# Second and third attention: TensorE's products of one step in another order

## The chip, the cores and the metric

The kernel runs on one core of a Trainium2 chip. The metric is the device time of the whole program in microseconds (us). The kernel before takes 845.35 us (median of 3 runs, 844.32 to 845.65).

## The reference, cut to what matters

An activation `x` of 32 sequences x 64 tokens x 128 channels goes through four pairs of a cross-attention and a feed-forward part, each added to the residual:

```python
x = x + L0_xattn(ctx, layernorm(x));  x = x + L0_ffn(layernorm(x))
x = x + L1_xattn(layernorm(x), ctx);  x = x + L1_ffn(layernorm(x))
x = x + L2_xattn(layernorm(x), ctx);  x = x + L2_ffn(layernorm(x))
x = x + L3_xattn(layernorm(x), ctx);  x = x + L3_ffn(layernorm(x))
```

The change touches `L2_xattn` (16 heads of 8 channels, causal mask) and `L3_xattn` (16 heads of 8 channels, a window added to the scores), with what runs beside them. For one sequence both do:

```python
q, k, v = heads(x @ Wq.T + bq), heads(ctx @ Wk.T + bk), heads(ctx @ Wv.T + bv)   # 16 heads of 8
p = softmax(mask(q @ k.T / sqrt(8)))
out = merge(p @ v) @ Wo.T + bo
```

## The kernel before, in words

Numbering the attentions of the kernel 0 to 3, the second attention of the title is `attention(2, ...)` and the third is `attention(3, ...)` (function from L1941). Tokens are cut in 16 tiles of 128 (two sequences each). The work on a tile is cut in jobs, and each engine has an ordered list of pairs (job, lag). `att_steps` (L1320) and `late_order` (L2247) write out each engine's instruction order: in step s an engine does, in the order of its list, each job for tile s minus lag. Every engine runs its list in order, and waits on semaphores where a job needs another engine's result. The lists are `ATT_PE`, `ATT_ACT`, `ATT_DVE`, `ATT_POOL` (L1300 to L1303) for the second attention, and `LATE_PE` and the like (L2239 to L2244) for the third, which also carry the end of the L2 feed-forward ("f2 ...") and the L3 feed-forward ("f3 ...").

TensorE's jobs in one step, with the part of the 128 x 128 array that each addresses (rows x columns):

- `s`: four mask products (L1976, 64 x 128), then the scores, 16 instructions (L1986, 32 x 64). The first waits until VectorE has read the scores of the tile before (`spent`).
- `lnt`, `lnt0`: one transpose of a normalised tile (L639, whole array).
- `v`: values, 8 instructions (L2001, 128 x 64). Second attention only.
- `ot`, `t`, `out`: transpose of the attended tile (L2008), 8 transposes of the probabilities (L2016), the output projection, 2 instructions (L2022). All whole array.
- `av`: probabilities times values, 64 instructions (L2035, 128 x 32).
- `qk`: keys and queries (L2044, L2046), whole array.
- `f2 out` (L2438), `f2 turn` (again L639), `f3 gate` (L2516), `f3 p` (L2523): whole array.

In the second attention all of a tile's jobs overlap over 9 steps; in steps 9 to 16 every job occurs, `lnt` first occurs in step 9, `qk` last in step 17, `lnt0` last in step 16. After step 19 a written-out order takes over (`DRAIN_PE`, L1305), which `drained` (L1314) puts in the place of the tail of the list. In the third, `lnt` first occurs in step 8, `s` last in step 20, `f2 turn` last in step 18.

The eight PSUM banks are handed out per job (`ATT_BANKS` L1299, `LATE_BANKS` L2234). A job that fills a bank (`fill`, L261) waits until whoever read the fill before it in that bank is done. In the second attention `ot`, `out` and `qk` have bank 7, `v` and `av` bank 6, `t1` and `lnt0` bank 5, `t0` and `lnt` bank 4. In the third `f2 turn`, `t1` and the first half of `f3 p` have bank 7, and so has `lnt` from tile 5 on (bank 6 before that); `ot`, `out` and `av` have bank 4.

The lists that read these banks are not touched by the diff:

```python
ATT_ACT = [("lnt", 9), ("v", 5), ("ot", 7), ("t", 5), ("qk", 2), ("lnt0", 1), ("s", 4)]
ATT_DVE = [("own", 0), ("max", 4), ("tail", 8), ("add", 7), ("s", 4), ("apply", 0), ("rsum", 6), ("stats", 7), ("av", 6)]
LATE_ACT = [("qk", 4), ("ot", 7), ("t", 6), ("v", 5), ("f3 p", 0), ("f2 round", 0), ("f2 store", 3), ("s", 5), ("f3 tanh", 0), ("lnt", 8)]
```

ScalarE copies `lnt` (L649), `v` (two instructions, L2073), `ot` (L2078), `t` (two, L2084) and `qk` (L2091, L2092) out of PSUM and takes the exponential (`s`, L2097); in the third it also rounds (`f2 round`, L2448), stores the turned tile of `f2 turn` (`f2 store`, L649) and scales expert products (`f3 p`, L2546). VectorE takes the row maximum of the scores (`max`, L2110), adds `out` to the residual (`add`, L576), subtracts the maximum (`s`, L2120, which ends the use of the scores), and normalises (`rsum` L2130, `av` L2143). `out` on TensorE waits for ScalarE's copy of `ot`.

Of the kernel before, what the change touches and what calls it, by code (L numbers as in the profile page):

```python
# [148 lines left out]
def build(nc, A, out, stop=99):  # L149
    banks = Banks()  # L150
    ctx = ExitStack()
    with ctx:
# [1144 lines left out]
        END_BANKS = {("ha1A", PREV): 7, ("ha1B", PREV): 5, ("f21", PREV): 4, ("hh1", LAST): 5, ("f110", LAST): 6, ("f111", LAST): 7,  # L1297
                     ("ha1A", LAST): 5, ("ha1B", LAST): 4, ("f21", LAST): 6, ("xo", PREV): 4, ("xo", LAST): 4}
        ATT_BANKS = {"s0": 0, "s1": 1, "s2": 2, "s3": 3, "lnt": 4, "v": 6, "ot": 7, "t1": 5, "t0": 4, "out": 7, "av": 6, "qk": 7, "lnt0": 5}  # L1299
        ATT_PE = [("s", 4), ("lnt", 9), ("v", 5), ("ot", 7), ("t", 5), ("out", 7), ("av", 6), ("qk", 2), ("lnt0", 1)]  # L1300
        ATT_ACT = [("lnt", 9), ("v", 5), ("ot", 7), ("t", 5), ("qk", 2), ("lnt0", 1), ("s", 4)]
        ATT_DVE = [("own", 0), ("max", 4), ("tail", 8), ("add", 7), ("s", 4), ("apply", 0), ("rsum", 6), ("stats", 7), ("av", 6)]
        ATT_POOL = [("root", 0), ("km", 2), ("tail", 7), ("bias", 8), ("own", 1)]  # L1303
# [9 lines left out]

        def drained(order, drain):  # L1314
            rest = [x for x in drain if x[0] not in ("K", "V", "Kh", "largest")]
            at = order.index(rest[0])
            assert sorted(order[at:]) == sorted(rest), (order[at:], rest)
            return order[:at] + drain

        def att_steps(order, done=()):  # L1320

            return [x for step in range(TILES + ATT_LAST) for x in ((kind, step - lag) for kind, lag in order)
                    if 0 <= x[1] < TILES and x not in done]
# [92 lines left out]
        def whole(turn, mix, end, engine):  # L1416
# [7 lines left out]
        a2_pe, a2_act, a2_dve, a2_pool = (att_steps(order, done) for order, done in (  # L1424
            (ATT_PE, pe_order), (ATT_ACT, act_order), (ATT_DVE, dve_order), (ATT_POOL, POOL_END)))
        a2_pe, a2_act, a2_dve = drained(a2_pe, DRAIN_PE), drained(a2_act, DRAIN_ACT), drained(a2_dve, DRAIN_DVE)
        END_BANKS.update(DRAIN_BANKS)
        a2_pool = POOL_END + a2_pool
# [792 lines left out]
        def sm(name, i=0, n=None):  # L2221
# [11 lines left out]
        f2, a3, f3 = Fills(), Fills(), Fills()  # L2233
# [2 lines left out]
        G3 = ((0, 4), (4, 8), (8, 12), (12, 15), (15, TILES))  # L2236
        GATE_AT = (12, 17, 21, 23, 25)
        P_AT = (13, 14, 17, 18, 19, 20, 21, 21, 23, 23, 24, 25, 28, 31, 32, 33)
        LATE_PE = [("f3 gate", 0), ("s", 5), ("qk", 4), ("ot", 7), ("t", 6), ("out", 7), ("f3 p", 0), ("f2 out", 2), ("f2 turn", 3), ("av", 6),  # L2239
                   ("lnt", 8)]  # L2240
        LATE_ACT = [("qk", 4), ("ot", 7), ("t", 6), ("v", 5), ("f3 p", 0), ("f2 round", 0), ("f2 store", 3), ("s", 5), ("f3 tanh", 0), ("lnt", 8)]
        LATE_DVE = [("f3 top", 0), ("max", 5), ("f2 apply", 3), ("tail", 8), ("add", 7), ("s", 5), ("stats a", 7), ("f3 p", 0), ("f2 add", 2),
                    ("rsum", 6), ("stats b", 7), ("f2 stats a", 2), ("av", 6), ("f2 stats b", 2), ("f2 whole", 0), ("f3 weights", 0)]
# [3 lines left out]
        def late_order(order):  # L2247

            out = []
            for step in range(LATE_STEPS):  # L2250
                for kind, lag in order:
                    if kind in ("f3 p", "f3 pair", "f3 sum"):
                        out += [(kind, n) for n in range(TILES) if P_AT[n] == step]
                    elif kind[:3] == "f3 ":
                        out += [(kind, g) for g in range(len(G3)) if GATE_AT[g] == step]
                    elif 0 <= step - lag < TILES:
                        out += [(kind, step - lag)]
            return out

        def plan_late(order):  # L2260

            jobs, turn = [], 0
            end = order.index(("s", TILES - 1)) + 3
            for i, (kind, n) in enumerate(order):
                fills = f2 if kind[:3] == "f2 " else f3 if kind[:3] == "f3 " else a3
                for job in LATE_OUT.get(kind, (kind,)):
                    k = 6 if job == "lnt" and n < P_AT[0] - 8 else LATE_BANKS[job]
                    if i > end and kind == "f3 p":
                        k, turn = (5, 7)[turn] if turn < 2 else (0, 1, 2, 3, 5)[(turn - 2) % 5], turn + 1
                    jobs.append((fills, LATE_JOBS.get(job, job), n, k))  # L2270
            banks.plan_jobs(jobs)

        plan_late(late_order(LATE_PE))
        tail_f2 = Tail(f2, [crow[:, 1, :]])
# [360 lines left out]
        def late_pe_run(pe):  # L2635
            for kind, n in late_order(LATE_PE):
                if kind[:3] == "f2 ":
                    f2_pe(pe, kind, n)
                elif kind[:3] == "f3 ":
                    f3_pe(pe, kind, n)  # L2640
                else:
                    last_tiles["pe"](pe, kind, n)
# [172 lines left out]
```

How the kernel before makes its waits and increments, by code:

```python
        def fill(pe, plan, job, t):  # L261
            pe.wait_ge(free[plan.bank(job, t)], plan.before(job, t, 1))
# [6 lines left out]
        def filled(eng, plan, job, t):  # L270
            eng.wait_ge(full[plan.bank(job, t)], plan.before(job, t, 1))
# [1 line left out]
        def stored(eng, plan, job, t):  # L274
            eng.wait_ge(free[plan.bank(job, t)], plan.before(job, t, 2))
# [20 lines left out]
        def have(eng, *names):  # L297
            for n in names:
                eng.wait_ge(loaded[n], 16)
# [5 lines left out]
        def sp_load_be2(sp):  # L305
            sp.wait_ge(zeroed, 1)
            for q in range(3):
                for n in range(2):
                    sp.dma_start(be2[32 * q + E * n:32 * q + E * (n + 1), n, :], A["b_e2"]).then_inc(loaded_be2, 16)
            sel = A["const"][0:E, slice(CONST["sel"][0], CONST["sel"][0] + EC * P)].rearrange("e (c h k) -> e c h k", c=EC, h=2)
            masks = sel32.rearrange("e (m h k) -> e m h k", m=len(MASKS), h=2)
            for n in range(2):
                for h in range(2):
                    sp.dma_start(masks[E * n:E * (n + 1), n:6:2, h, :], sel[:, 1 - h:EC - h, h, :]).then_inc(loaded_sel, 16)
                sp.dma_start(masks[E * n:E * (n + 1), 6, n, :], sel[:, n * (EC - 1), n, :]).then_inc(loaded_sel, 16)
            for q in range(3):
                sp.dma_start(selw32[32 * q + 2 * E:32 * q + 2 * E + 2, :],
                             A["const"][0:2, CONST["selw"][0]:CONST["selw"][0] + 2 * P]).then_inc(loaded_sel, 16)
```

## Time and profile before

| | us |
|---|---|
| median of 3 runs | 845.35 |
| the profiled execution, its time | 847.62 |
| the profiled execution, its span | 845.5 |
| TensorE matmuls busy in the span | 808.1 (96%) |
| VectorE busy | 629.2 (74%) |
| ScalarE busy | 563.5 (67%) |
| GpSimd busy | 286.7 (34%) |

The second attention's steps lie from about 608 to 680 us of the span, the third's from about 721 to 822 us. Rows of the timeline give the start of a group of equal instructions, how long it was busy, the engine, the line, the operation, what it writes and reads with the shape, and its count; in brackets the idle time of the engine before it and what the profile takes to have ended it. A matmul's end is modelled and overlaps the next one, so spacing from start to start is what adds up along TensorE.

### The profile page before, as it was taken

Reading aid. Unit: us, or ns where it says so; the run is one execution under the profiler, and the core shown is the slowest. Engines: PE = TensorE matmul, PEld = TensorE weight load, DVE = VectorE, ACT = ScalarE, POOL = GpSimd, SP = SyncE. Lnnn points to the kernel's source line nnn. Section 1 sums busy time; section 2 is a strip of 40 time slices with the busy share of each in tenths; the row PEclk is TensorE's granted clock in tenths of the full one; section 3 lists DMA queues with packets and bytes.
Section 4 is the critical chain, followed back from the end, with each engine's and each line's share of the span. In section 5 each row is a group of like instructions: output and inputs, shape, how many; then the busy total and the mean of one; then the engine's idle time right before and its main releaser. Section 6 shows DMA issues by size and latency. Waiting matters only on the chain.

```text
span 845.5 us, 20299 instructions
## 1 busy us (share of the span) xinstructions
PE 808.1 (96%) x7358; PEld 565.8 (67%) x7358; DVE 629.2 (74%) x1586; ACT 563.5 (67%) x1598; POOL 286.7 (34%) x587
## 2 busy tenths in 40 slices
PE   8999999999999999899999999999899989999986
PEld 8887888999998987554444444444467665676652
DVE  5678777777777665766875967765989867899866
ACT  3666667777777776796455576456478779778744
POOL 4246444454444335200000000002147520345445
PEclk9999999999999999999999999999999999999999
DMA  8700000000000000000000000000000000000000
GB/s 336 170 3 1 1 1 2 1 2 1 1 2 2 2 1 2 1 1 0 1 0 1 1 1 0 1 0 1 1 28 3 3 3 1 3 3 3 16 15 26
DMA packets 7886, 13.54 MB, mean 16 GB/s; under 512 B 4342, under 2 KB 5100, under 8 KB 7532
## 3 DMA queue, kind: packets, MB, share of 16 engines
q1 hardware_dynamic: 7788, 12.24, 4.6%
q8 instruction: 60, 0.98, 0.5%
q14 instruction: 38, 0.31, 0.1%
HBM read 11.19 MB, written 1.05 MB: 14 GB/s over the span
## 4 chain that ended last, share of the span: by engine, by line
PE 68%; DVE 13%; ACT 8%; issue 5%; POOL 4%; DMA 1%; DVEq 0%; POOLq 0%; SPq 0%; ACTq 0%
PE psum L1561 10%; PE psum L772 7%; PE psum L812 6%; PE psum L840 6%; PE psum L755 5%; PE psum L764 3%; ACT arena L910 2%; PE psum L2016 2%; PE psum L1547 2%; PE psum L1570 2%; PE psum L2523 2%; DVE arena L2120 2%; PE psum L2401 2%; PE psum L1986 2%; PE psum L829 2%
## 5 line engine op out<-in xcount | busy, mean ns | idle before, releaser
L517 POOL TENSOR_TENSOR ve<-mv,epsv 128x1 f32<-128x1 f32 x176 | 35.7, 203 | 420.9 <-DVE mv L512 420.9
L1561 PE MATMUL psum<-arena,w1f 128*128 128x512 f32 x240 | 109.5, 592 | 0.0
L520 POOL TENSOR_TENSOR rstd<-ve,epsv 128x1 f32<-128x1 f32 x176 | 101.3, 575 | 13.8
L910 ACT ACTIVATE arena<-psum,negmax 128x128 f32<-128x128 f32 x256 | 90.6, 407 | 22.1 <-DVE negmax L1010 22.1
L1561 PEld LDWEIGHTS psum<-arena,w1f 128*128 128x128 f32 x240 | 45.5, 190 | 48.7 <-issue 44.3
L1100 POOL TENSOR_TENSOR arena<-arena,rsum 128x512 f32<-128x512 f32 x64 | 65.7, 1047 | 24.6 <-DVE rsum L1016 24.6
L1010 DVE TENSOR_REDUCE negmax<-psum 128x8 f32<-128x1024 f32 x32 | 39.2, 1225 | 32.9 <-PE psum L812 32.9
L910 ACT ACTIVATION_READ_ACCUMULATOR arena<-psum,negmax 128x1 f32 x256 | 63.3, 247 | 0.0
L755 PE MATMUL psum<-arena,sclA 128*128 128x128 f32 x512 | 62.5, 275 | 0.1
L772 PE MATMUL psum<-arena 128*128 128x512 f32 x128 | 61.5, 599 | 0.9 <-DVE arena L1005 0.6
L755 PEld LDWEIGHTS psum<-arena,sclA 128*128 128x128 f32 x512 | 59.7, 192 | 0.3 <-ACT arena L964 0.3
L840 PE MATMUL psum<-prjB,arena 128*128 128x128 f32 x512 | 59.9, 275 | 0.0
L812 PE MATMUL psum<-arena 128*128 128x128 f32 x512 | 59.9, 275 | 0.0
L812 PEld LDWEIGHTS psum<-arena 128*128 128x128 f32 x512 | 58.7, 192 | 1.6 <-issue 1.4
L840 PEld LDWEIGHTS psum<-prjB,arena 128*128 128x128 f32 x512 | 58.5, 192 | 0.2 <-issue 0.2
L526 DVE TENSOR_SCALAR yln<-x_tok,mv,rstd 128x128 f32<-128x128 f32 x128 | 50.6, 407 | 7.9 <-POOL rstd L520 7.5
L649 ACT ACTIVATE lnT<-psum 128x128 f32<-128x128 f32 x96 | 26.2, 277 | 38.2 <-PE psum L639 37.8
L999 DVE COPY arena<-psum 128x512 f32<-128x512 f32 x64 | 42.5, 677 | 6.6 <-PE psum L755 6.3
L507 DVE BATCH_NORM_STATS2 st<-x_tok 128x6 f32<-128x128 f32 x128 | 36.0, 281 | 13.6 <-DMA x_tok<-in_x_tok 5.0
L2110 DVE TENSOR_REDUCE arena<-psum 128x16 f32<-128x1024 f32 x32 | 39.2, 1225 | 6.9 <-PE psum L1986 6.5
L576 DVE TENSOR_TENSOR x_tok<-x_tok,psum 128x128 f32<-128x128 f32 x80 | 22.7, 284 | 28.8 <-PE psum L900 13.6
L2120 DVE TENSOR_TENSOR arena<-psum,arena 128x1024 f32<-128x1024 f32 x32 | 39.0, 1218 | 0.2
(375 smaller groups left out, 1970.9 us busy)
## 6 DMA issues: line engine op xcount, KB each, us to landing
w<-in_w0qk SPq DMA_DIRECT2D x2, 512.0 KB, 5.0
w<-in_w0vo SPq DMA_DIRECT2D x1, 1024.0 KB, 7.6
cT<-in_cT SPq DMA_DIRECT2D x1, 1024.0 KB, 16.2
out<-x_tok SPq DMA_DIRECT2D x4, 256.0 KB, 2.2
rows<-in_rows SPq DMA_DIRECT2D x1, 836.0 KB, 13.5
x_tok<-in_x_tok SPq DMA_DIRECT2D x1, 768.0 KB, 9.8
ctx_tok<-in_ctx_tok SPq DMA_DIRECT2D x1, 768.0 KB, 11.1
wa<-in_wa SPq DMA_DIRECT2D x1, 768.0 KB, 17.8
```

The lines of the kernel that those rows point to most:

```text
L520: pool.tensor_tensor(rstd[:, u, self.i:self.i + 1], ve[:, u, self.i:self.i + 1], epsv[:, 1:2], ALU.pow) \
L526: nc.vector.tensor_scalar(yln[:, u, self.i, :], src, mv[:, u, self.i, 0:1], rstd[:, u, self.i:self.i + 1], ALU.subtract, ALU.mult).then_in ...
L755: m = nc.tensor.matmul(ps(k, P, j * P), sclA[:, 4 * c + j, :], kvT[:, t.n % 2, :, S:P], start=True, stop=True)
L772: nc.tensor.matmul(ps(a0.bank(job, t)), kvk[:, t.n % 2, b, :], pT0[:, b, 4 * half:4 * half + 4, :], start=True, stop=True).then_inc(full[a ...
L812: m = nc.tensor.matmul(ps(a0.bank(job, t), P, j * P), q0T[:, u, b, h:h + 2, :].rearrange("p h q -> p (h q)"), kvT[:, u, b, :], start=True, ...
L840: m = nc.tensor.matmul(ps(a0.bank("out", t), D), u0T[:, u, h, :], prjB[:, h, :], start=h == 0, stop=h == H0 - 1)
L910: m = nc.scalar.activation(e0[:, b, g, :], ps(k, P, j * P), ACT.Exp, bias=negmax0[:, b, g:g + 1], accum_out=sum0[:, b, g:g + 1])
L999: nc.vector.tensor_copy(q0T[:, t.n % 2, :, 4 * c:4 * c + 4, :], ps(k).rearrange("p (h b q) -> p b h q", h=4, b=2)) \
L1010: nc.vector.tensor_reduce(negmax0[:, b, :], psum[:, 2 * b:2 * b + 2, :].rearrange("p a (g k) -> p (a g) k", g=4), AX.X, ALU.max, negate=Tr ...
L1100: pool.tensor_tensor(p0[:, b, g, :], e0[:, b, g, :], rsum0[:, b, g].unsqueeze(2).to_broadcast((P, 4, P)), ALU.mult).then_inc(a0_probs, 1)
L1561: nc.tensor.matmul(ps(k), w1("e2", j * 384 + arg * D, j * 384 + (arg + 1) * D), f1_Hm[:, n, 2 * j + i, :], start=False, stop=False)
L2120: nc.vector.tensor_tensor(e2[:, u, :, :].rearrange("p (a h) k -> p a h k", h=QUAD), psum[:, 0:4, 0:QUAD * S].rearrange("p a (h k) -> p a h ...
```

## The change

In the second attention `v` comes before `lnt` instead of behind it, and `av` comes last in the step, behind `qk` and `lnt0`, instead of ahead of them. In the third attention `lnt` and `av` change places, so that `av` comes last. `drained` now finds the start of the tail of the list by the earliest of its jobs, so that the written-out end is used as before. No product, no bank and no other engine's list is changed.

```diff
-        ATT_PE = [("s", 4), ("lnt", 9), ("v", 5), ("ot", 7), ("t", 5), ("out", 7), ("av", 6), ("qk", 2), ("lnt0", 1)]
+        ATT_PE = [("s", 4), ("v", 5), ("lnt", 9), ("ot", 7), ("t", 5), ("out", 7), ("qk", 2), ("lnt0", 1), ("av", 6)]
...
         def drained(order, drain):
             rest = [x for x in drain if x[0] not in ("K", "V", "Kh", "largest")]
-            at = order.index(rest[0])
+            at = min(order.index(x) for x in rest)
...
-        LATE_PE = [("f3 gate", 0), ("s", 5), ("qk", 4), ("ot", 7), ("t", 6), ("out", 7), ("f3 p", 0), ("f2 out", 2), ("f2 turn", 3), ("av", 6),
-                   ("lnt", 8)]
+        LATE_PE = [("f3 gate", 0), ("s", 5), ("qk", 4), ("ot", 7), ("t", 6), ("out", 7), ("f3 p", 0), ("f2 out", 2), ("f2 turn", 3),
+                   ("lnt", 8), ("av", 6)]
```

## Rows read from the trace of the kernel before

**Rows 1.** The page, part 1: busy time of each engine.

```profile
PE 808.1 (96%) x7358; PEld 565.8 (67%) x7358; DVE 629.2 (74%) x1586; ACT 563.5 (67%) x1598; POOL 286.7 (34%) x587
```

**Rows 2.** Timeline of TensorE, second attention, step 16: start, busy, engine, line.

```profile
661.64 0.39 PE L1976 MATMUL psum<-m23b,twiceb 64*128 64x256 bf16 x4
...
662.58 0.33 PE L639 MATMUL psum<-const,yln 128*128 128x128 f32 x1
662.84 0.45 PE L2001 MATMUL psum<-wa,cT 128*64 128x64 f32 x8
663.22 0.33 PE L2008 MATMUL psum<-const,arena 128*128 128x128 f32 x1
663.39 1.04 PE L2016 MATMUL psum<-const,arena 128*128 128x128 f32 x8
664.36 0.46 PE L2022 MATMUL psum<-wa,arena 128*128 128x128 f32 x2
664.75 0.74 PE L2035 MATMUL psum<-arena 128*32 128x18 f32 x64
665.42 0.49 PE L2044 MATMUL psum<-cT,wa 128*128 128x128 f32 x2
...
665.97 0.27 PE L639 MATMUL psum<-const,yln 128*128 128x128 f32 x1
666.34 0.39 PE L1976 MATMUL psum<-m23b,twiceb 64*128 64x256 bf16 x4
```

**Rows 3.** Timeline of VectorE in the same step.

```profile
664.86 0.29 DVE L576 TENSOR_TENSOR x_tok<-x_tok,psum 128x128 f32<-128x128 f32 x1 [0.36 <-POOL x_tok L620]
665.07 1.22 DVE L2120 TENSOR_TENSOR arena<-psum,arena 128x1024 f32<-128x1024 f32 x1
```

**Rows 4.** Timeline of TensorE, the first instruction of step 19.

```profile
675.73 0.39 PE L1976 MATMUL psum<-m23b,twiceb 64*128 64x256 bf16 x4 [0.85 <-DVE arena L2120]
```

**Rows 5.** Timeline of ScalarE in step 16 of the second attention.

```profile
663.10 0.29 ACT L649 ACTIVATE lnT<-psum 128x128 f32<-128x128 f32 x1
...
663.94 0.28 ACT L2078 ACTIVATE arena<-psum 128x128 f32<-128x128 f32 x1
```

**Rows 6.** Timeline of TensorE, second attention, step 7.

```profile
619.75 0.39 PE L1976 MATMUL psum<-m23b,twiceb 64*128 64x256 bf16 x4 [0.46 <-DVE arena L2120]
...
620.69 0.45 PE L2001 MATMUL psum<-wa,cT 128*64 128x64 f32 x8
```

**Rows 7.** Timeline of TensorE, third attention, ends of steps 14 and 15.

```profile
773.25 0.27 PE L639 MATMUL psum<-const,yln 128*128 128x128 f32 x1
773.45 0.74 PE L2035 MATMUL psum<-arena 128*32 128x18 f32 x64
...
774.38 0.39 PE L1976 MATMUL psum<-m23b,twiceb 64*128 64x256 bf16 x4
...
779.05 0.33 PE L639 MATMUL psum<-const,yln 128*128 128x128 f32 x1 [0.23 <-ACT lnT L649]
779.32 0.39 PE L1976 MATMUL psum<-m23b,twiceb 64*128 64x256 bf16 x4
```

**Rows 8.** Timeline of ScalarE, third attention, store of step 14's `f2 turn`.

```profile
773.55 0.28 ACT L649 ACTIVATE lnT<-psum 128x128 f32<-128x128 f32 x1
```

**Rows 9.** Timeline of ScalarE, third attention, step 19, `f3 p`.

```profile
802.49 1.15 ACT L2546 ACTIVATE w0q<-psum,w1f 128x128 f32<-128x128 f32 x4
```

**Rows 10.** Timeline of TensorE, third attention, start and end of step 20.

```profile
804.17 0.39 PE L1976 MATMUL psum<-m23b,twiceb 64*128 64x256 bf16 x4
...
808.24 0.74 PE L2035 MATMUL psum<-arena 128*32 128x18 f32 x64
810.08 0.33 PE L639 MATMUL psum<-const,yln 128*128 128x128 f32 x1 [1.10 <-DVE f0w L2602]
810.24 0.96 PE L2516 MATMUL psum<-w,lnT 128*128 128x8 f32 x8
```

**Rows 11.** Busy time by stretch: stretch, length, each engine, granted clock, DMA.

```profile
812.00:814.00 2.00, 2.00 (x8) 1.48 (x7) 1.86 (x16) 1.19 (x2) 0.37 (x1) 0.50 0.01 4
```

## The prediction

> **What bounds the kernel now.** The page's first part comes first: matmuls fill 96% of the span [rows 1]. But their ends are modelled and overlap, so that share doesn't tell whether TensorE is late or merely waits. I therefore read TensorE's timeline of one full step of the second attention from start to start: masks at 661.64 us, `lnt` 662.58, `v` 662.84, `ot` 663.22, `t` 663.39, `out` 664.36, `av` 664.75, `qk` 665.42, `lnt0` 665.97, next masks 666.34 [rows 2]. A step is 4.70 us. Two of its pieces matter: masks to `out` 2.72, and `out` to the next masks 1.98.
>
> VectorE's timeline explains the second piece. It takes `out` at 664.86, 0.04 after its modelled end at 664.82 (the row names a GpSimd addition as the releaser, but the one that the code waits for here belongs to a job six steps earlier). The addition ends at 665.15, and the subtraction that frees the scores at 666.29 [rows 3]. TensorE's masks start 0.05 later. That TensorE's other work isn't the bound in this piece is seen where `qk` and `lnt0` have run out: masks at 666.34 and at 675.73, two steps later, are again 9.39 = 2 x 4.70 apart, with 0.85 us idle before the latter [rows 2, 4]. So a full step has about 0.1 us of slack on TensorE in that piece, and `av` has a free place there.
>
> ScalarE's timeline explains the first piece. It stores `lnt` from 663.10, then `v` in two instructions, then copies `ot` from 663.94 to 664.22 [rows 5]; `out` starts 0.14 later [rows 2]. So ScalarE's in-order list, `lnt`, `v`, `ot`, already sets `out`.
>
> **The change, part by part: second attention.** *What it removes.* `lnt` next to `ot` saves one change of the array's tiling per step in steps 9 to 19; `av` last, followed by the masks, saves one in steps 6 to 17; in the third attention it is one in 10 steps. That is 33. `lnt` to `t` takes 0.81 us now; with the new order it is 0.38 (`v` to a whole-array job) + 0.17 (first whole-array job to the next) + 0.12 (the spacing of the eight transposes, 0.97/8) = 0.67 [rows 2]. That is 0.14 a step, if nothing else holds `out` back.
>
> *What it adds, 1: ScalarE meets `v` and `lnt` in the wrong order.* Its list still takes `lnt` first, and TensorE now makes it last. `v` goes to the masks + 0.94, where `lnt` stood (in step 7, without `lnt`, `v` also comes 0.94 after the masks [rows 6]). `lnt` follows at + 0.94 + 0.38 = 1.32, ends 0.33 later, and ScalarE takes it 0.04 after that, at 1.69; now it is at 663.10 - 661.64 = 1.46. From that store to the end of the `ot` copy it is 1.12 [rows 5], and 0.14 more to `out`: masks + 2.95 instead of 2.72 [rows 2]. So 0.23 is lost and the 0.14 is never seen. Queued behind `lnt` on ScalarE are `v`, `ot` and `t`; TensorE's `out` waits for `ot`, and VectorE for `out`.
>
> *What it adds, 2: `qk` waits for VectorE's addition.* `out` and `qk` share bank 7, and `av` stood between them. Now `qk` may start only when the addition has read `out`: 0.79 after `out` started [rows 2, 3], + 0.05 for the semaphore. Then `qk` to `lnt0` 0.55, `lnt0` to `av` 0.20 (as from `f2 turn` to `av`, 773.25 to 773.45 [rows 7]), `av` to what follows 0.67 [rows 2]: masks at `out` + 2.26 instead of 1.98, 0.28 later. VectorE's subtraction, done at `out` + 1.93, is no longer what the masks wait for.
>
> A full step becomes 2.95 + 2.26 = 5.21 against 4.70, + 0.51. Eight such steps (9 to 16): 4.1. Steps 7 and 8 have no `lnt` and pay only the second item, 2 x 0.28 = 0.6. Step 17 has no `lnt0` (0.11): 0.4. Steps 18 and 19 have no `qk`; their `av` lies beside VectorE's work, and they pay the first item, 2 x 0.23 = 0.5. Step 6 has no `out` and idles 0.46 before the next masks [rows 6], which covers its `av`: 0. **Second attention: + 5.6.**
>
> What I cost at nothing: `v` in bank 6 must wait for VectorE to have read the `av` of the step before, which now ends close to the masks. I take it as just in time; without that cover it is up to 0.1 in each of 13 steps. `lnt` shares bank 4 with `t0`, whose four transposes start some 0.7 after it; ScalarE's store covers that by a few hundredths. The DMAs and the queues of SP and GpSimd hold no moved instruction.
>
> **Third attention.** Steps 8 to 12: `lnt` has bank 6 and the next `qk` waits for ScalarE's store, which comes after the exponential whichever place `lnt` has on TensorE: 0. From step 13 on `lnt` has bank 7, as `f2 turn` directly ahead of it has. Until now `av` covered the store in between. Step 14: `f2 turn` starts at 773.25, ScalarE stores it from 773.55 to 773.83 [rows 7, 8]; `lnt` can then start at about 773.89, `av` 0.20 later, the masks 0.67 after that: 774.76 instead of 774.38, + 0.38. Steps 13, 14, 17 and 18 are alike: 1.5. In step 15 `lnt` already waits for that store, at 779.05 [rows 7]; `av` now follows it instead of lying ahead: 779.05 + 0.20 + 0.67 = 779.92 against 779.32, + 0.60. Step 16 ends in a wait of the `f3 gate` that covers it: 0. Step 19 has `f3 p` in bank 7, which ScalarE frees at 803.64 [rows 9]: masks at 803.64 + 0.06 + 0.20 + 0.67 = 804.57 against 804.17, + 0.40 [rows 10]. Step 20: `lnt` waits until 810.08 for VectorE's `f3 p`, and `av`, which ran at 808.24, is now queued behind it: gate at 810.08 + 0.87 = 810.95 instead of 810.24, + 0.71 [rows 10]. **Third attention: + 3.2.**
>
> The sum, 5.6 + 3.2 = 8.8, is made in the profiled execution, which took 847.62 with a span of 845.5. That is 2.3 above the median of the runs. I apply the difference to the median: 845.35 + 8.8 = 854.1, rounded to **854**.
>
> Not seen in the trace of before is how the clock reacts. It was at 0.50 of full speed, the 1.2 GHz level, between 812 and 814 [rows 11], behind the idle stretch ahead of `lnt` at 810.08. Products there take twice as long, so those 2 us hold 1 us of loss. Bounds: the dip vanishes, - 1; a second one like it, + 1. I take 0, as idle time before and behind `av` merely change places.
>
> **A rule that favours the change.** In the rows, going on in one tiling costs 0.12 per instruction, and a change 0.2 to 0.26 [rows 2, 7]. The Trainium skill, page TensorEngine Tiling (Array Packing), section Key Properties, says that changing the tiling mode drains TensorE; the rows agree. By that rule alone, an estimate, 33 changes fewer at some 0.1 each would give about - 3 us. It is the first rival's case.
>
> **Rivals.**
>
> *Only the drains count (faster).* The new waits would have to be hidden. It gives 11 x 0.14 = 1.5 in the second attention (its other saved change lies beside VectorE's subtraction, which ends at `out` + 1.93 all the same) and 0.14 in each of the five third-attention steps 13, 14, 17, 18 and 19, where TensorE is late: 0.7. So 845.35 - 2.2 = 843.1. For it: TensorE's 96%. Against it: both bank waits follow from the bank lists, and ScalarE's order was left alone. It decides if `qk` starts within about 0.5 us of `out`, as the masks then meet the subtraction's end again. Chance 0.07.
>
> *ScalarE has room, the banks don't.* If the copy of `ot` has slack that I don't see, the first item is 0 and the saved 0.14 counts: steps 9 to 16 cost 0.28 - 0.14 = 0.14, 1.1 together; with 0.6 for steps 7 and 8, 0.03 for step 17, - 0.3 for steps 18 and 19, and 3.2, it is + 4.6: 850. For it: ScalarE is busy only 67% [rows 1]. Against: the gap of 0.14 from copy to `out` [rows 2, 5] shows none. Chance 0.12.
>
> *VectorE falls behind too.* `av` ends later against the masks, so VectorE's `rsum` and all behind it slide; if the row maximum then starts late in every step by the 0.1 to 0.2 that I cost at nothing, 25 steps give 2.5 to 5 more: 857 to 859. Chance 0.1.
>
> *Gains and waits cancel.* The size of both new waits would have to be a quarter of mine. Chance 0.04.
>
> **How the numbers follow.** My forecast as summed has 0.67, centre 854, own range 850.5 to 857 (clock, and 0.1 per step either way in the second attention). A change of 0.2% (1.7 us) is what a measurement of this kernel can tell. The slower cases (forecast, ScalarE with room, VectorE behind) make 0.89, faster 0.07, same 0.04. The range that leaves out no more than 2 in 10 takes in the second rival and the lower half of the third: 849 to 858.
>
> **What would show it.** Right: masks about 5.2 us apart in the second attention's full steps; `qk` about 0.84 after `out`, idle before it until VectorE L576; ScalarE idle before its store of `lnt` (L649), which starts 1.7 after the masks; `out` 2.95 after the masks; in the third, `lnt` 0.6 after `f2 turn`, released by ScalarE L649, and `av` behind the 810.08 wait. Wrong: masks 4.7 apart or less; `qk` right behind `out`; `out` earlier than 2.72 after the masks.

## The result and the profile after

The changed kernel takes **856.26 us** (median of 4 runs, 855.14 to 859.63), the kernel before 845.14 on the same occasion (4 runs, 844.32 to 845.65). The medians lie 11.1 us apart; the ratio reported with the runs is 1.014, 95% interval 1.0123 to 1.0157, so the change makes the kernel slower. The forecast was 854, range 849 to 858. The profiled execution of the changed kernel took 855.14 with a span of 853.0, 7.5 more than the profiled span of before.

The page's first part, to be held against [rows 1]: every engine has as much work as before, and TensorE's share falls because the span grew.

```profile
PE 806.3 (95%) x7358; PEld 564.5 (66%) x7358; DVE 631.0 (74%) x1586; ACT 562.8 (66%) x1598; POOL 287.0 (34%) x587
```

Where the 7.5 us lie shows in the busy time by stretch, cut at five events that both kernels have: the masks of step 6 of the second attention; the first product of the L2 feed-forward, behind that attention; the first masks of the third attention; its last masks (step 20); the gate behind them; the end. Columns: stretch, length, each engine's busy time, granted clock, DMA share, GB/s. First before, then after:

```profile
615.84:695.59 79.75, 74.24 (x1725) 53.14 (x1725) 65.89 (x168) 59.78 (x150) 42.97 (x92) 1.00 0.04 10
695.59:721.69 26.10, 23.85 (x164) 14.19 (x165) 18.12 (x42) 23.79 (x36) 2.59 (x6) 0.96 0.00 1
721.69:804.17 82.48, 78.74 (x1555) 56.32 (x1555) 75.60 (x236) 64.72 (x160) 35.84 (x79) 0.99 0.02 6
804.17:810.24 6.07, 4.97 (x101) 3.00 (x101) 5.13 (x16) 4.53 (x12) 2.88 (x6) 1.00 0.01 4
810.24:845.50 35.26, 26.11 (x152) 14.35 (x151) 21.80 (x105) 14.57 (x51) 19.46 (x37) 0.91 0.06 23
```

```profile
615.56:700.31 84.75, 73.96 (x1726) 52.45 (x1725) 66.80 (x168) 59.91 (x150) 43.32 (x92) 1.00 0.03 9
700.31:725.49 25.18, 22.93 (x163) 13.34 (x164) 18.19 (x42) 23.76 (x36) 2.33 (x6) 1.00 0.00 1
725.49:810.70 85.21, 78.03 (x1555) 56.09 (x1555) 76.82 (x236) 65.11 (x161) 36.35 (x80) 1.00 0.02 6
810.70:817.62 6.92, 5.10 (x107) 3.05 (x100) 4.72 (x12) 4.36 (x12) 2.62 (x5) 1.00 0.01 4
817.62:853.00 35.38, 26.04 (x159) 14.77 (x151) 22.08 (x107) 14.14 (x50) 19.43 (x37) 0.90 0.06 24
```

The second attention grew by 5.0, the third by 2.7 + 0.85 up to the gate. Between them before is 0.9 *longer*, because its profiled execution spent some us around 720 at half clock (0.96 and 0.99 in the two rows). In other profiles of kernels with the old third attention that stretch is clean, and the third row is 82.0 instead of 82.48. So what the change itself did is 5.0 + 3.2 + 0.85 = 9.05 us.

TensorE's timeline of the changed kernel: a full step of the second attention, to be held against [rows 2]; the ends of steps 14 and 15 of the third, against [rows 7]; and step 20, against [rows 10].

```profile
660.54 0.39 PE L1976 MATMUL psum<-m23b,twiceb 64*128 64x256 bf16 x4
...
661.54 0.45 PE L2001 MATMUL psum<-wa,cT 128*64 128x64 f32 x8
661.92 0.33 PE L639 MATMUL psum<-const,yln 128*128 128x128 f32 x1
...
662.20 1.08 PE L2016 MATMUL psum<-const,arena 128*128 128x128 f32 x8
663.47 0.46 PE L2022 MATMUL psum<-wa,arena 128*128 128x128 f32 x2 [0.20 <-ACT arena L2078]
664.31 0.49 PE L2044 MATMUL psum<-cT,wa 128*128 128x128 f32 x2 [0.38 <-DVE x_tok L576]
...
665.06 0.74 PE L2035 MATMUL psum<-arena 128*32 128x18 f32 x64
665.73 0.39 PE L1976 MATMUL psum<-m23b,twiceb 64*128 64x256 bf16 x4
...
777.26 0.27 PE L639 MATMUL psum<-const,yln 128*128 128x128 f32 x1
777.90 0.33 PE L639 MATMUL psum<-const,yln 128*128 128x128 f32 x1 [0.37 <-ACT lnT L649]
778.16 0.74 PE L2035 MATMUL psum<-arena 128*32 128x18 f32 x64
778.84 0.39 PE L1976 MATMUL psum<-m23b,twiceb 64*128 64x256 bf16 x4
...
783.50 0.33 PE L639 MATMUL psum<-const,yln 128*128 128x128 f32 x1 [0.90 <-ACT lnT L649]
...
784.44 0.39 PE L1976 MATMUL psum<-m23b,twiceb 64*128 64x256 bf16 x4
...
816.61 0.33 PE L639 MATMUL psum<-const,yln 128*128 128x128 f32 x1 [1.82 <-DVE f0w L2602]
816.87 0.83 PE L2035 MATMUL psum<-arena 128*32 128x18 f32 x64
817.62 1.22 PE L2516 MATMUL psum<-w,lnT 128*128 128x8 f32 x8
```

All the waits that were forecast stand in the brackets: `out` waits for ScalarE's copy of `ot` (L2078), `qk` for VectorE's addition (L576), `lnt` of the third attention for ScalarE's store of `f2 turn` (L649). The step is 665.73 - 660.54 = 5.19: masks to `out` 2.93, `out` to `qk` 0.84, `out` to masks 2.26. Seven of the eight full steps (9 to 16) take 5.18 or 5.19; step 11 takes 5.53, because VectorE stands idle for 0.21 ahead of L507 there (the profile names no releaser, only "issue") and so reads `av` late, for which `v` waits. The timelines of VectorE and ScalarE in that step, against [rows 3] and [rows 5]:

```profile
663.97 0.29 DVE L576 TENSOR_TENSOR x_tok<-x_tok,psum 128x128 f32<-128x128 f32 x1 [0.59 <-PE psum L2022]
664.17 1.22 DVE L2120 TENSOR_TENSOR arena<-psum,arena 128x1024 f32<-128x1024 f32 x1
...
662.29 0.28 ACT L649 ACTIVATE lnT<-psum 128x128 f32<-128x128 f32 x1 [0.68 <-PE psum L639]
...
663.05 0.28 ACT L2078 ACTIVATE arena<-psum 128x128 f32<-128x128 f32 x1
```

ScalarE, which waited for nothing here before, is idle 0.68 ahead of `lnt`, with `v` and `ot` queued behind it. VectorE's subtraction starts at 664.17 as early against `out` as before, but the masks come 0.34 after its end instead of 0.05: it no longer sets them.

### The profile page after: what moved, and what is told of

It is laid out like the page before. It is cut to its first block, busy times and chain, and to the rows that moved or that the text cites. A ratio compares the mean times of both kernels' runs of the same rounds, so it can differ in the third digit from the quotient of the medians.

```text
span 853.0 us, 20299 instructions
## 1 busy us (share of the span) xinstructions
PE 806.3 (95%) x7358; PEld 564.5 (66%) x7358; DVE 631.0 (74%) x1586; ACT 562.8 (66%) x1598; POOL 287.0 (34%) x587
## 4 chain that ended last, share of the span: by engine, by line
PE 69%; DVE 13%; ACT 9%; issue 5%; POOL 3%; DMA 0%; DVEq 0%; POOLq 0%; SPq 0%; ACTq 0%
PE psum L1561 10%; PE psum L772 6%; PE psum L812 6%; PE psum L840 5%; PE psum L755 5%; PE psum L764 3%; ACT arena L910 2%; PE psum L1547 2%; PE psum L1570 2%; PE psum L1986 2%; PE psum L2016 2%; PE psum L2035 2%; PE psum L639 2%; PE psum L2401 2%; PE psum L2523 2%
## 5 line engine op out<-in xcount | busy, mean ns | idle before, releaser
L526 DVE TENSOR_SCALAR yln<-x_tok,mv,rstd 128x128 f32<-128x128 f32 x128 | 50.9, 409 | 8.0 <-POOL rstd L520 7.5
L649 ACT ACTIVATE lnT<-psum 128x128 f32<-128x128 f32 x96 | 26.1, 277 | 44.6 <-PE psum L639 44.2
L507 DVE BATCH_NORM_STATS2 st<-x_tok 128x6 f32<-128x128 f32 x128 | 36.0, 282 | 13.6 <-DMA x_tok<-in_x_tok 4.8
L576 DVE TENSOR_TENSOR x_tok<-x_tok,psum 128x128 f32<-128x128 f32 x80 | 22.6, 283 | 30.9 <-PE psum L900 13.6
L639 PE MATMUL psum<-const,yln 128*128 128x128 f32 x112 | 31.1, 288 | 9.2 <-DVE yln L526 3.8
## 6 DMA issues: line engine op xcount, KB each, us to landing
ctx_tok<-in_ctx_tok SPq DMA_DIRECT2D x1, 768.0 KB, 11.1
```

Of the source, the lines that this page charges most:

```text
L526: nc.vector.tensor_scalar(yln[:, u, self.i, :], src, mv[:, u, self.i, 0:1], rstd[:, u, self.i:self.i + 1], ALU.subtract, ALU.mult).then_in ...
L639: nc.tensor.transpose(ps(k, P), yln[:, t.n % 2, norm.i, :], ident).then_inc(full[k], 1)
```

## The experiments

Each kernel is the one before with the edit shown; times are medians beside runs of the kernel before on the same chip; ratios with 95% intervals are those reported with the runs, which are not exactly the ratios of the medians. All of them also have the change's line in `drained`.

**The two halves.** *second_only*: the change's `ATT_PE` alone. *third_only*: its `LATE_PE` alone.

> Edit: the second attention's new order alone; the third keeps the order of before. Theory (two new waits, ScalarE's order and the bank of `qk`): masks 5.18 us apart in steps 9 to 16 as in the changed kernel, 5.0 to 5.6 us slower than before in all: 850 to 851. Rival (the loss comes mainly from the third attention, or from the clock): within 2 us of before.

> Edit: the third attention's new order alone. Theory (`lnt` waits for the store of `f2 turn`, and in step 20 `av` waits behind `lnt`): the second attention's masks stay 4.70 apart, in the third `lnt` follows `f2 turn` by 0.64 in steps 13, 14, 17 and 18; 3.2 to 3.6 us slower than before, 848 to 849. Rival (the saved change of tiling pays for the wait): within 1 us of before.

second_only took 850.76 against 844.77, ratio 1.0073 (1.0051 to 1.0095), + 6.0; third_only 850.21, ratio 1.0058 (1.0038 to 1.0078), + 5.4. The halves add up: 6.0 + 5.4 = 11.4 against 11.1 for the whole. The first is as expected. The second is 1 to 2 us over its expectation, though its interval (848.0 to 851.4) takes in part of what was expected. In its trace the third attention is as long as in the changed kernel (85.22 and 6.92), but the stretch behind it holds more time at half clock:

```profile
814.00:816.00 2.00, 2.00 (x54) 1.97 (x51) 0.59 (x3) 0.02 (x1) 1.03 (x3) 0.60 0.03 8
816.00:818.00 2.00, 2.00 (x11) 2.00 (x11) 1.55 (x16) 0.81 (x2) 0.87 (x2) 0.50 0.00 0
818.00:820.00 2.00, 2.00 (x6) 1.18 (x5) 1.32 (x7) 0.66 (x2) 0.00 (x0) 0.50 0.01 4
820.00:822.00 2.00, 2.00 (x5) 0.80 (x3) 0.23 (x1) 1.14 (x4) 0.33 (x1) 0.70 0.00 0
```

Those 8 us lose 2 x (0.40 + 0.50 + 0.50 + 0.30) = 3.4, and from the gate to the end this profile takes 37.01 us, against 35.38 in the changed kernel's.

**One item at a time in the second attention.** *av_only*: the old order with `av` last. *v_only*: `v` ahead of `lnt`, `av` at its old place. *v_act*: as v_only, and ScalarE takes `v` ahead of `lnt` too.

```diff
 av_only
+        ATT_PE = [("s", 4), ("lnt", 9), ("v", 5), ("ot", 7), ("t", 5), ("out", 7), ("qk", 2), ("lnt0", 1), ("av", 6)]
 v_only
+        ATT_PE = [("s", 4), ("v", 5), ("lnt", 9), ("ot", 7), ("t", 5), ("out", 7), ("av", 6), ("qk", 2), ("lnt0", 1)]
 v_act, as v_only and
+        ATT_ACT = [("v", 5), ("lnt", 9), ("ot", 7), ("t", 5), ("qk", 2), ("lnt0", 1), ("s", 4)]
```

> Edit: in the second attention only `av` goes last; `lnt` stays ahead of `v`; third as before. Theory: `out` stays 2.72 after the masks, `qk` waits for VectorE's addition, the next masks come 2.26 after `out` instead of 1.98: 4.98 a step, 11 steps with `out` and `qk`: 3 us slower, 848. Rival (`av` late for VectorE is what costs, so that this edit carries the whole loss of the second attention): 5 us slower, 850.

> Edit: in the second attention only `v` goes ahead of `lnt`; `av` stays ahead of `qk`; third as before. Theory: ScalarE gets `lnt` 1.69 after the masks instead of 1.46, `out` comes 2.95 after them instead of 2.72, and the rest of the step stays 1.98: 4.93 a step, 11 steps: 2.5 us slower, 847.6. Rival (ScalarE has room, one change of tiling less): `out` 2.58 after the masks, 1.5 us faster, 843.6.

> As v_only (v ahead of lnt in the second attention, av at its old place), and ScalarE's list takes v ahead of lnt too. Theory (the prediction's first item): v_only's steps of 4.885 us instead of 4.70 came from ScalarE, which waited for lnt with v, ot and t queued behind it. In TensorE's new order v is done at masks + 1.39; two copies of 0.6 together, lnt 0.24 later, the copy of ot ends at masks + 2.5 and no longer sets out; the second four transposes of t share bank 4 with lnt and wait for its store until about masks + 2.28, so out comes at masks + 2.72 to 2.77: 4.70 to 4.77 a step, 844.5 to 845.5 us. Rival: out is late because TensorE's own chain is longer with v first; then out stays at masks + 2.9 and the time at about 846.2 as for v_only.

av_only took 848.96 against 844.77, ratio 1.0049 (1.0032 to 1.0066). TensorE's timeline has the second item alone:

```profile
650.78 0.39 PE L1976 MATMUL psum<-m23b,twiceb 64*128 64x256 bf16 x4
...
653.50 0.46 PE L2022 MATMUL psum<-wa,arena 128*128 128x128 f32 x2
654.34 0.49 PE L2044 MATMUL psum<-cT,wa 128*128 128x128 f32 x2 [0.38 <-DVE x_tok L576]
...
655.77 0.39 PE L1976 MATMUL psum<-m23b,twiceb 64*128 64x256 bf16 x4
```

Masks to `out` 2.72 as before, `out` to masks 2.27: + 0.29 a step, forecast 0.28. Its second attention, cut as above, is 82.72 us, 3.0 over before as expected, though the medians are 4.2 apart. v_only took 846.22, ratio 1.0019 (1.0005 to 1.0033): 1.4 us slower, where 2.5 was expected. It has the first item alone: `out` 2.91 after the masks, again released by L2078, the masks 1.98 behind it, 4.88 a step instead of the 4.93 expected; and behind step 19 it is 0.4 shorter than before. v_act took 844.76 against 844.91, ratio 0.9996 (0.9983 to 1.0008): with ScalarE's list turned round too, no loss is measured any more. Its step is still 4.80, because the wait that v_act's expectation named is there: the second four transposes wait for the store of `lnt`, which has their bank, and the eight take 1.43 us instead of 1.08:

```profile
653.95 1.43 PE L2016 MATMUL psum<-const,arena 128*128 128x128 f32 x8
655.22 0.39 PE L2022 MATMUL psum<-wa,arena 128*128 128x128 f32 x2
```

So `out` is no earlier than in v_only (655.22 - 652.32 = 2.90), and the rival of that expectation has the step's first piece right, for another reason. But the masks follow 1.90 after `out` instead of 1.98, and the stretch of the second attention as cut above is 80.24 us, against 79.75 for before and 81.03 for v_only. That ScalarE's order is one cause is shown by L2078 no longer standing in `out`'s bracket; what it costs by itself isn't shown, as the bank's wait covers it.

**Freeing `qk` of the addition.** *second_banks*: the change's second attention, with the banks of `qk` and `lnt0` exchanged. *av_banks*: av_only with that exchange.

```diff
-        "out": 7, "av": 6, "qk": 7, "lnt0": 5}
+        "out": 7, "av": 6, "qk": 5, "lnt0": 7}
```

> Edit: the second attention's new order (third as before), and the banks of `qk` and `lnt0` exchanged (`qk` 5, `lnt0` 7), so that VectorE's addition stands behind `lnt0` and no longer ahead of `qk`. Theory (two separate waits): `qk` starts about 0.4 after `out`, the next masks come 1.98 after `out` again, while `out` stays 2.92 after the masks: 4.90 a step. The stretch to the feed-forward falls from 5.0 us over before to about 1.3, as with `v` moved alone; 846. Rival (the step is bound by `av` ending late, or by the sum of TensorE's work): 5.0 us stay.

> Edit: in the second attention only `av` goes last (`lnt` ahead of `v`, third as before), and `qk` and `lnt0` exchange banks. Theory: neither new wait is left; ScalarE gets `qk` 0.6 earlier and starts on `lnt` as soon as it is made, so that `out` comes about 0.1 earlier: 4.60 a step against 4.70 of before, 1 us faster, 844. Rival (without the waits the saved change of tiling counts in full): 0.2 to 0.3 a step, 2 to 3 us faster. Rival (another wait takes over): slower than before.

Both expectations fell: 854.54 against 844.42, ratio 1.0116 (1.0098 to 1.0134), and 851.25, ratio 1.0078 (1.0061 to 1.0096). Each is slower than the same kernel *without* the exchange. The wait itself was gone: `qk` comes 0.40 after `out`, the masks 1.97. But a step of av_banks is 5.27, and of second_banks 5.68. The timeline of av_banks over VectorE, GpSimd and TensorE behind one subtraction:

```profile
645.49 1.14 DVE L526 TENSOR_SCALAR yln<-x_tok,mv,rstd 128x128 f32<-128x128 f32 x1
645.50 1.04 POOL L2159 TENSOR_TENSOR arena<-arena 128x512 f32<-128x512 f32 x1 [1.10 <-ACT arena L2092]
...
647.08 0.27 DVE L2143 TENSOR_TENSOR arena<-psum,arena 128x128 f32<-128x128 f32 x1
...
647.40 0.28 PE L2001 MATMUL psum<-wa,cT 128*64 128x64 f32 x2 [0.50 <-DVE arena L2143]
```

An earlier `qk` lets GpSimd multiply the keys (L2159) earlier, in the very moment in which VectorE starts `apply`, a normalising product (L526). (The expectations below call L2159 an addition; the code multiplies.) That product takes 1.14 us here and ends 0.09 after GpSimd's instruction; then come the reciprocal, the reading of `av` (L2143), and only then `v`, which shares bank 6 with `av`.

**Moving the product out of the way.** *av_banks_apply*: av_banks, with `apply` at the end of VectorE's step. *second_all*: the change's second attention with the exchanged banks, this `apply`, and v_act's ScalarE list.

```diff
-        ATT_DVE = [("own", 0), ("max", 4), ("tail", 8), ("add", 7), ("s", 4), ("apply", 0), ("rsum", 6), ("stats", 7), ("av", 6)]
+        ATT_DVE = [("own", 0), ("max", 4), ("tail", 8), ("add", 7), ("s", 4), ("rsum", 6), ("stats", 7), ("av", 6), ("apply", 0)]
```

> As av_banks (only av moved to the end of the step, banks of qk and lnt0 exchanged), and VectorE takes the tile's own normalising product (job apply, L526) at the end of its step instead of directly behind the subtraction. Theory: in av_banks the step of 5.27 us came from that product, which lasted 1.14 us beside GpSimd's addition L2159 instead of 0.34, and held back rsum, the read of av (L2143) and with it v, which shares bank 6 with av. With the product out of GpSimd's way, L2130 starts within 0.2 us of the masks, v is no longer held up, out comes 2.72 after the masks and the masks 1.98 after out: 4.70 us a step as before, 11 steps x 0.57 less than av_banks, 844 to 846 us. Rival: v waits for the read of av because av itself is last on TensorE, whatever VectorE does beside it; then the step stays at 5.2 or more and the time at about 851.

> The whole new order of the second attention (v ahead of lnt, av last; the third as before) with every wait mended that I know of: ScalarE takes v ahead of lnt, qk and lnt0 exchange banks, VectorE's apply goes to the end of its step. Theory: both added waits go, the step is 4.70 to 4.8 us (out at masks + 2.7 to 2.8, masks 1.98 behind it, by VectorE's subtraction), 844 to 846 us: two changes of tiling fewer a step bring nothing, as TensorE's chain is not what ends either piece. What can spoil it: v is now the first product behind the masks and needs VectorE's read of av, which ends some 0.9 after the masks: up to 0.1 a step more, 847. Rival (the changes of tiling are worth their time once the waits are gone): 4.5 us a step, 842 to 843.

845.33 against 844.91, ratio 1.0009 (0.9996 to 1.0021), and 844.53, ratio 0.9998 (0.9987 to 1.0008): both level with before. Moving one product of VectorE, with TensorE's order untouched, gave back some 6 of the 6.8 us that av_banks had lost; its step is 4.70. The duration of L526 in nanoseconds (min/median/max) over the second attention of av_banks, then of av_banks_apply (L526 runs in two jobs; it is `apply` that meets L2159):

```profile
L526 DVE TENSOR_SCALAR yln<-x_tok,mv,rstd x17: 336/577/1139, 627.8 to 669.5; 128x128 f32<-128x128 f32 x17
```

```profile
L526 DVE TENSOR_SCALAR yln<-x_tok,mv,rstd x17: 335/337/360, 628.9 to 668.2; 128x128 f32<-128x128 f32 x17
```

second_all holds the change's whole order at 4.765 a step. Two changes of tiling fewer in each step bring nothing by themselves: masks to `out` is set by the store of `lnt`, for which the second four transposes wait 0.17, the rest by VectorE's subtraction.

```profile
649.75 0.66 PE L2016 MATMUL psum<-const,arena 128*128 128x128 f32 x4 [0.17 <-ACT lnT L649]
```

**Taking VectorE out of it.** *av_sub_first*: av_banks_apply, and VectorE subtracts before it adds; `lnt0` moves to bank 4.

```diff
+        ... "qk": 5, "lnt0": 4}
+        ATT_DVE = [("own", 0), ("max", 4), ("tail", 8), ("s", 4), ("add", 7), ("rsum", 6), ("stats", 7), ("av", 6), ("apply", 0)]
```

> As av_banks_apply, where the step was 4.70 us with av last, and VectorE's subtraction (L2120) still set the masks 1.98 after out; now VectorE's list takes the subtraction ahead of the addition of out (L576), and lnt0 has bank 4, which t0 has left by then, in place of bank 7, which would now wait for the later addition. Theory: with two bank waits and GpSimd's collision gone, only the subtraction hides what the saved change of tiling is worth. It now ends some 0.5 earlier, TensorE's own chain sets the step: out at masks + 2.72, av at out + 1.15, masks 0.67 behind it, 4.55 a step, 0.15 less in some 10 steps and a little more in steps 18 and 19: 842.5 to 843.5 us, 1.4 to 2.4 below before. Rival: another link of VectorE's ring (row maximum, rsum, the delayed addition) takes the subtraction's place and the step stays at 4.65 to 4.7, 844.5 to 845.

844.08 against 845.64, ratio 0.9983 (0.997 to 0.9997): **1.6 us faster than before**, by an interval that just excludes 1, and the only kernel of the study that beats it. The second attention's stretch is 77.46 us instead of 79.75. That stretch starts behind step 5, which takes 8.45 us here instead of 7.73: `lnt0` now has bank 4, and the next job that fills this bank (L1609) waits 0.64 for its store. From the first masks on, the trace up to the L2 feed-forward is 1.57 shorter than before, about as much as the medians. TensorE's timeline:

```profile
651.52 0.39 PE L1976 MATMUL psum<-m23b,twiceb 64*128 64x256 bf16 x4
...
654.24 0.46 PE L2022 MATMUL psum<-wa,arena 128*128 128x128 f32 x2
...
655.38 0.86 PE L2035 MATMUL psum<-arena 128*32 128x18 f32 x64
656.18 0.39 PE L1976 MATMUL psum<-m23b,twiceb 64*128 64x256 bf16 x4
```

No bracket is left in this step: TensorE waits for nothing that the profile shows. This step is 4.66, the others around it 4.54 (in this one a row of `av` is 0.12 longer), as expected. So the saved change of tiling is worth at most 0.16 a step, and only where it is TensorE's chain that ends last. Before's order of TensorE with VectorE's subtraction ahead of the addition was not run, so how much of the 0.16, and of the 1.6 us, is the tiling and how much VectorE's new order stays open.

**The third attention.** *third_early*: its new order up to step 18, the old one from step 19. *third_turn4*: its new order, with `f2 turn` in bank 4.

```diff
 third_early
+        LATE_PE_END = LATE_PE[:-2] + [LATE_PE[-1], LATE_PE[-2]]
-                for kind, lag in order:
+                for kind, lag in (LATE_PE_END if order is LATE_PE and step >= 19 else order):
 third_turn4
-        "f2 turn": 7, "lnt": 7, "av": 4
+        "f2 turn": 4, "lnt": 7, "av": 4
```

> Edit: the third attention's new order up to step 18, from step 19 on the order of before (`av` ahead of `lnt`); second as before. Theory: steps 19 and 20 lose their 0.44 and 0.85 of delay, and the idle time of TensorE ahead of `lnt` in step 20 is as before, and with it the number of stretches at half clock behind it: 2.7 us slower than before, 847.5. Rival (the clock has nothing to do with the order of step 20): 4.1 of the 5.4 us stay, 849.

> Edit: the third attention's new order (second as before), and `f2 turn` fills bank 4 instead of 7, so that `lnt` need not wait for ScalarE's store of it; `av`, in bank 4, does. Theory (the shared bank makes the wait): `lnt` starts 0.11 after `f2 turn`, `av` 0.65 after it, the masks 1.32 after it instead of 1.57 now and 1.13 before: 0.25 less in each of steps 13, 14, 17 and 18, 1 to 1.3 us faster than with the third attention's new order alone. Rival (what costs is that `av` ends later for VectorE, whatever TensorE waits for): no difference.

third_early took 847.56 against 844.42, ratio 1.0032 (1.0017 to 1.0046), as expected. In the traces steps 19 and 20 are 1.3 us of the change's loss; the medians of third_only and third_early, each against its own runs of before, lie 2.3 apart. third_turn4 took 852.47, ratio 1.0101 (1.008 to 1.0122), and its expectation fell. `lnt` does start right behind `f2 turn`, and steps 13 to 18 are shorter than third_only's by 0.14 to 0.69 each. But `av` has bank 4 itself, which I had overlooked:

```profile
746.86 0.74 PE L2035 MATMUL psum<-arena 128*32 128x18 f32 x64 [0.80 <-ACT lnT L649]
```

In steps 6 to 10, where `f2 turn` was harmless, `av` now waits 0.8 for its store, and the step is 5.34 instead of 4.15 to 4.85.

## Why the prediction was right, point by point

**Item 1, ScalarE's order.** Forecast `out` at masks + 2.95; measured 2.93, and 2.91 with this item alone (v_only). Two small errors cancel: `v` starts 0.06 later than forecast (the cover for its bank that I took as just in time is gone by that much), and from `lnt`'s store to the end of the copy it is 1.04 instead of 1.12. ScalarE's list is one of two causes: the wait for `lnt`'s store in bank 4, which I cost at nothing, alone makes `out` come at 2.90 (v_act).

**Item 2, `qk` behind the addition.** Forecast `qk` at `out` + 0.84 and masks at `out` + 2.26; measured 0.84 and 2.26, and 2.27 alone (av_only).

**The second attention's sum.** Forecast + 5.6, measured + 5.0. The full steps take 5.19, forecast 5.21; steps 9 to 16 add 4.15, forecast 4.1 (0.49 in a usual step; the odd step 11 of the changed kernel, 5.53, and an odd step 12 of before, 4.81, make up the rest); step 17 0.39, step 18 0.20. Steps 7 and 8 cost 0.41 and 0.30 instead of 0.28 each. What was mis-sized is the end: from step 19 on I had + 0.23, and it came to - 0.45. In before, `av` of tile 14 has a pause of 0.86 us in its middle, which the changed kernel doesn't have; no run settles why.

**The third attention's sum.** Forecast + 3.2, measured + 4.05. The places were right: steps 13, 14, 17, 18 and 19 lose 0.44 each (forecast 0.38 and 0.40), step 15 0.66 (0.60), step 16 0.09 (0), step 20 0.85 (0.71). The common 0.06 is the spacing from `lnt` to `av`, which I took from `f2 turn` to `av` as 0.20; behind `lnt` it is 0.26 (777.90 to 778.16). Steps 8 and 9 gain 0.08 each, which I take for the saved change of tiling (step 10 gains nothing). Unforeseen is step 11, + 0.43, where the gate's job, which begins with extra products (L268), waits for VectorE. The changed kernel's timeline there:

```profile
754.67 1.06 DVE L526 TENSOR_SCALAR yln<-x_tok,mv,rstd 128x128 f32<-128x128 f32 x2
...
755.20 0.45 POOL L620 TENSOR_TENSOR x_tok<-x_tok,crow 128x128 f32<-128x128 f32 x1 [0.63 <-DVE yln L526]
...
757.66 0.68 PE L268 MATMUL psum<-const 128*128 128x128 f32 x4 [0.56 <-DVE x_tok L578]
```

The two products take 1.06 instead of 0.68 in before, and end 0.08 after a GpSimd addition beside them: the look of av_banks' collision, on another pair of lines. third_only, third_early and third_turn4 have the same 1.06, av_only has 0.68. It wasn't tried by itself.

That the two sums together, 9.05 measured against 8.8, come out so close is partly luck: the second attention is 0.6 below its forecast and the third 0.85 above it, and neither the end of the one nor step 11 of the other was on my list.

**The clock, costed at 0 with bounds of 1 either way.** This is the term that was mis-sized, and it is the main reason why the median is 2 us over the forecast. The changed kernel's profile at half clock, behind the wait of 1.82 us ahead of `lnt` in step 20, to be held against [rows 11]:

```profile
818.00:820.00 2.00, 2.00 (x13) 2.00 (x13) 1.39 (x15) 0.28 (x1) 1.72 (x4) 0.59 0.04 8
820.00:822.00 2.00, 2.00 (x9) 1.55 (x8) 1.82 (x11) 1.19 (x2) 0.17 (x1) 0.55 0.01 4
```

That is a loss of 2 x (0.41 + 0.45) = 1.7. Before loses as much in its profile, where I read 1 out of [rows 11]: the 2 us on either side of that row have a granted clock of 0.88 and 0.77, so the stretch I looked at was cut too short. The length of the stretch from the gate behind step 20 to the end agrees: 33.6 to 33.7 us in the six profiles without such a loss, 35.2 to 35.4 in the seven with one (before and the changed kernel among them), 37.0 in third_only.

As both profiles have one, it is no part of the 9.05. But it comes and goes from run to run. The four runs of the changed kernel have spans of 853.0, 853.3, 854.9 and 857.6 at mean granted clocks of 0.996, 0.996, 0.994 and 0.991. Among the 76 runs of before that were taken beside the experiments, the median span is 843.8 at a clock of 0.996 (21 runs) and 845.0 at 0.994 (13 runs). At equal clock the first three are thus 9.2, 9.5 and 9.9 longer. So some 9.5 of the 11.1 is the change's own work and waits, and the other 1.6 a clock that was lower on average in these four runs.

Why it was lower is not shown. The long wait ahead of step 20's `lnt` is not enough: third_only has it and the longest stretch at half clock, but third_turn4 has the same 1.82 and none. Its busy time from the gate to the end:

```profile
816.38:850.10 33.72, 24.39 (x158) 13.34 (x151) 22.14 (x107) 14.08 (x50) 19.44 (x37) 0.98 0.07 25
```

Of the eleven profiles with the old wait of 1.1, six have a loss like the changed kernel's (before and third_early among them) and five have none (av_only among them).

**The rivals.** Only the drains count: second_all shows what it lacked, for with the waits mended the order is level with before, not faster. ScalarE has room: v_only's 2.91 says no. VectorE falls behind too: not in the changed kernel, whose row maximum starts at most 0.02 later in the step than in before (step 11 apart); but it is what happened in av_banks, in a worse form than I had thought of. Gains and waits cancel: no, both waits came at nearly the size forecast, far from a quarter of it.

## What to carry to other kernels

Before an order is changed to save a few hundredths per product, list for each moved product who reads its bank next and in which order the readers take their inputs; here two such lists foretold 0.5 us a step against a saving of 0.15. When a wait is removed, ask what the freed instruction triggers on the engines behind it: an earlier `qk` cost 6 us through GpSimd. And give an uncertain clock its full stretch in the range: here one stretch at half clock is 1.7 us, more than the whole loss of v_only.

## What the runs showed of the hardware

A VectorE product of 128x128 in SBUF (L526) lasts 0.34 us alone and 1.14 beside a GpSimd multiplication of 128x512 (L2159, 1.04) that starts in the same moment; av_banks_apply keeps the two apart, and the product is at 0.34 and the 6 us are back. GpSimd's own duration doesn't change. The Trainium skill, page SBUF — State Buffer, section Who interferes with whom, says that a VectorE instruction in one of its two-port modes, which `tensor_scalar` can enter, contends with GpSimd for a shared pair of SBUF ports: whichever issues first has the pair for its whole instruction, and the other is blocked until it is done. No run here shows which mode L526 was in. The trace agrees with the full block (645.49 + 1.14 is 0.09 past the end of L2159); as to the order, VectorE's row starts 0.01 ahead of GpSimd's and is the one held up, so the start in the profile doesn't tell who came first. L2143, which takes one of its inputs from PSUM, is not held up: it lasts 0.27 us beside L2159 in before and 0.27 behind it in av_banks.

The time that TensorE spends at half clock differs from run to run of one kernel: the 76 runs of before have mean granted clocks of 0.994 to 1.000 and spans of 841.1 to 845.9 us. Runs of two kernels are best compared at equal clock. Span times mean granted clock is no substitute: over these 76 runs it still moves from 839.0 to 842.6.
